# Building a graph-attention mask by two chains of element scatters into DRAM tables instead of one-hot matmuls

## Chip, cores and metric

The kernel runs on one core of a Trainium2 chip. The metric is the device time of one execution in microseconds (us); lower is better. The kernel before took 1035.47 us in the median of three executions (1035.47 to 1037.88).

## What is computed

A layer on 384 nodes with 1024 features. The layer norm of the input `x` goes to two branches whose results are added to `x`: a graph attention (16 heads of 64) with an additive mask, and a linear-attention mixer. Then a second layer norm feeds a mixture of eight experts, two per node. The change touches the attention's mask only:

```python
edge_index = jnp.stack([src, dst])          # 6144 edges, sorted by dst
w = jax.nn.softplus(edge_type_weights)      # four weights
mask = jnp.full((N, N), -jnp.inf)
mask = mask.at[src, dst].set(w[edge_type - 1])    # types 0 to 4; type 0 takes w[3]
diag = jnp.diagonal(mask)
mask = mask.at[idx, idx].set(jnp.where(jnp.isneginf(diag), w[3], diag))
scores = jnp.einsum('hnd,hmd->hnm', q2, k2) * scale + mask[None]
```

Where a pair (src, dst) occurs several times, one of its edges gives the weight: in both kernels the last one. The mask is needed for the first time by the scores of head 0.

## The kernel before

Five engines run hand-written instruction streams, which wait for each other by semaphores. TensorE (PE) does the matmuls, VectorE (DVE), ScalarE (ACT) and GpSimd (POOL) prepare operands and evict results, SyncE (SP) issues the weight loads. All products are made in three passes: a float32 operand is split in a high part (`hi`, on ACT) and a rest (`lo`, on DVE), and PE adds hi·hi, hi·lo and lo·hi.

The layer's weights come in 88 pieces of 128 output columns. SP fetches them two at a time (`fetch(n)` brings pieces 2n and 2n+1) into a ring of four, ACT's `hi(k)` and DVE's `lo(k)` (L1392) split piece k, and PE's `piece` (L962) or, for two pieces at once, `wide` (L975) uses it. The order of the pieces is the clock of the program:

- pieces 0 to 7, wide: the mixer's values. PE waits for `csum_ready` (L1005) before piece 4; DVE gives it with the copy at L1450.
- pieces 8 to 25: the mixer's queries and keys, a head's features between two pieces (loop over `h`, from L1050 on PE, L753 on ACT, L1495 on DVE, L553 on POOL). POOL forms the rest of the query features (`qf_lo`, L557) and, on every other turn, the normalised output (`mix_norm`, L563), for which DVE's `mix_out` (L1484) waits.
- `T_V` = 24, `V2` = 32, `T_Q` = 40, `Q2` = 48, `T_K` = 56, `K2` = 64: the attention's six projections, eight pieces each. The first of each pair gives `T_hi`, `T_lo` (DVE's `t_low`, L1471), which the second needs.
- from piece 68 the heads of the attention (L1193), which need the mask at L1664; then the output projections and the experts.

The mask is built between pieces 30 and 57. `EDGE_AT` (L51) names 24 pieces, and after each of them PE runs an `edge_slot` (L1097). The edges come in three batches of 2048. For each batch four slots transpose edge keys (384·src + dst) into a bank, so that DVE can find repeats (L1585), and four slots multiply one-hot matrices that DVE made (L1574, L1575) into three banks; the value is a power of two that tells batch, column and type. DVE reads the banks at L1647 and turns the numbers into weights in `edge_mask` (L1596), among the pieces of `T_K` and `K2`:

```python
if k in EDGE_SLOT:
    edge_slot(EDGE_SLOT[k])
```

SP also writes 32 zero blocks (24 of 512 KB, 8 of 1 MB) for the experts, each behind a fetch (L443 to L450).

Of the kernel before, what the change touches and what calls it, by code (L numbers as in the profile page):

```python
# [50 lines left out]
EDGE_AT = [T_V + 6, T_V + 7, *range(V2, T_Q, 2), *range(T_Q, T_K + 2)]  # L51
EDGE_SLOT = {k: s for s, k in enumerate(EDGE_AT)}
# [7 lines left out]
EDGE_STEPS = 26  # L60
MASK_STEPS = 14
# [3 lines left out]
def build(nc, x, edges, etw, bias, wall, wf, wr, br, wffn, bffn, yrows, out):  # L65
    rows = yrows
    y_dram = nc.dram_tensor("y_rows", (NE * C, DM), F32, kind="Internal").ap()
    b_dram = nc.dram_tensor("b_dram", (3, NE * 3 * KT, P), BF16, kind="Internal").ap()
    with ExitStack() as ctx:
# [3 lines left out]
        def sem(name):  # L73
# [61 lines left out]
        ecol = free_d[:, 0:3 * ET]  # L135
        ekey = free_d[:, 48:48 + ET]
        eval_ = free_d[:, 64:64 + ET]
        edup = free_d[:, 80:80 + ET]
        epow = free_d[:, 96:96 + ET]
        escale = free_d[:, 112:113]  # L140
        ejunk = free_d[:, 128:256]
        kb = free_d[:, 256:768].rearrange("p (b n) -> p b n", b=4)
        node_iota = free_d[:, 768:768 + N]
        hot_s, hot_d = ([m[:, i:i + 2 * N].bitcast(BF16).rearrange("p (b n) -> p b n", b=4) for m, i in ((free_d, f), (dflat, KT * N + f))]
                        for f in (1152, 1920))
        ecol_i = free_d[:, 2688:2688 + EB * 3 * ET].bitcast(I32).rearrange("p (b c) -> p b c", b=EB)
        zero16 = free_d[:, 2832:2832 + N // 2].bitcast(BF16)
        tab, tmp, diag = free_d[:, 0:N], free_d[:, N:2 * N], free_d[:, 2 * N:2 * N + P]
# [10 lines left out]
        norm = sb("norm", [P, 2, N])  # L159

# [45 lines left out]
        kb_ready = sem("kb_ready")  # L206
# [17 lines left out]
        ekey_turned = sem("ekey_turned")  # L224
        edup_done = sem("edup_done")
        hots_ready = sem("hots_ready")
        hots_used = sem("hots_used")
        mask_read = sem("mask_read")
        mask_steps = sem("mask_steps")
# [172 lines left out]
        def _(sp):  # L402
# [101 lines left out]
        def _(pool):  # L504
            pool.memset(zero[:, :], 0.0).then_inc(consts, 1)
# [29 lines left out]

            pool.memset(ones32, 1.0).then_inc(ones_ready, 1)
# [10 lines left out]

            def expert(g, e):

                pool.wait_ge(biased, g + 1)  # L550
                pool.tensor_copy(pick[:, :], picks[:, bass.ds(e, 1)].to_broadcast([P, P])).then_inc(pick_ready, 1)

            for h in range(H + 4):  # L553
                if h < H:

                    pool.wait_ge(qf_hi, h + 1)
                    pool.tensor_tensor(qf_s[h % 2][:, 1, :, :], qf[h % 2], qf_s[h % 2][:, 0, :, :].bitcast(F32), ALU.subtract).then_inc(qf_lo, 1)  # L557
                if h % 2 == 1 and h >= 5:
# [5 lines left out]
                if h == H:  # L564

                    pool.wait_ge(qf_lo, H)
                    pool.wait_ge(kv_full, H)
                    pool.iota(node_iota, pattern=[[1, N]], base=0, channel_multiplier=0,
                              allow_small_or_imprecise_dtypes=True).then_inc(edge_consts, 1)
                    pool.memset(zero16, 0.0).then_inc(edge_consts, 1)  # L570
                    for i in range(ET):

                        last = pool.memset(epow[:, i:i + 1], 2.0 ** (4 * i - 38))
                    last.then_inc(edge_consts, 1)
                    pool.memset(escale, 2.0 ** -120).then_inc(edge_consts, 1)
                    pool.dma_start(ecol_i, edges).then_inc(in_edges, 16)

            for m in range(EB):
                for j in range(4):

                    pool.wait_ge(ekey_ready, m + 1)
                    if m + j:
                        pool.wait_ge(ekey_turned, 4 * m + j)
                    for i in range(4):
                        last = pool.tensor_copy(kb[:, i, :], ekey[:, 4 * j + i:4 * j + i + 1].to_broadcast([P, P]))
                    last.then_inc(kb_ready, 1)
# [58 lines left out]
        def _(act):  # L645
# [25 lines left out]
            def qk_high(c, m):  # L671

                if c >= 2:
# [59 lines left out]
            def features(h):  # L733
# [3 lines left out]
                elif h >= 3:  # L737
                    act.wait_ge(qf_lo, h - 1)
                for i in range(4):
# [6 lines left out]
                if h % 2:  # L746
                    act.wait_ge(feat_done, h + 1)
                    if h >= 3:
                        act.wait_ge(mix_full, h - 1)
                    for g in range(2):  # L750
# [210 lines left out]
        def _(pe):  # L961
# [29 lines left out]
            pe.wait_ge(consts, 6)  # L991
            pe.wait_ge(xn_ready, NT)
            for i in range(KT):
                gp_take(pe, "xnT", i)
                for t in range(NT):
# [101 lines left out]
            def edge_slot(s):  # L1097

                m, j = s // 8, s % 8
                if s == 0:  # L1100
                    pe.wait_ge(edge_consts, 4)
                    pe.wait_ge(evicted, 4)
                    pe.wait_ge(gp_dve, gp_by[:gp["feat", 4 * H - 1] + 1].count("dve"))
                    for t in range(NT):
                        pe.matmul(bank[BANKS + t][:, 0:N], zero16[:, 0:P], zero16, start=True, stop=True)
                if j < 4:

                    pe.wait_ge(kb_ready, m * 4 + j + 1)
                    if m + j:
# [793 lines left out]
```

## Time and profile before

| | before |
|---|---|
| median of three executions | 1035.47 us |
| the profiled execution | 1036.86 us |
| its span | 1035.1 us |
| PE busy | 994.3 us (96%) |
| DVE, ACT, POOL busy | 775.6, 636.0, 148.5 us |
| mean granted clock of PE | 0.992 of full speed |

The span runs from the first to the last instruction of the program; 1.76 us lie around it. A busy PE is not PE at its peak: a matmul's row lasts until its result has drained, and the next one starts before that. What a matmul costs in a stream is read from start to start. In 40 slices of the span PE is at nine tenths or more in nearly all; the transfers fill the DMA engines at the start and in the experts (the second half), and little between.

### The profile page before, as it was taken

The page shows a single profiled execution, that of the slowest core. Times are in us where ns is not written, and L with a number is a line of the kernel's source. Part 1 is how long each engine was busy: PE and PEld are TensorE (multiplying, and loading weights), DVE is VectorE, ACT ScalarE, POOL GpSimd, SP SyncE. Part 2 cuts the span into 40 slices and gives each one's busy share as a digit, 9 for nine tenths or more (in the row PEclk, how much of TensorE's full clock was granted, in tenths as well). Part 3 has the DMA queues.
Part 4 walks back from the last instruction along what each step waited for, and adds up shares of the span by engine and source line. Part 5 has one row for each costly group of instructions (what it writes and reads, how often), then busy time and mean ns, then how long its engine had stood idle before and what let it go on. Part 6 is the DMA issues. An engine that isn't in the chain of part 4 may idle for free.

```text
span 1035.1 us, 15030 instructions
## 1 busy us (share of the span) xinstructions
PE 994.3 (96%) x5191; PEld 845.7 (82%) x5227; DVE 775.6 (75%) x1082; ACT 636.0 (61%) x826; POOL 148.5 (14%) x188
## 2 busy tenths in 40 slices
PE   4999999999999999989999899999999999999998
PEld 4898999888889899978888777787888878787775
DVE  7446878867585869767754788888878888788787
ACT  4357787523221233789962667777777777777772
POOL 3003242510001002243320300000000000000013
PEclk9999999999999999989999899999999999999999
DMA  8562332446555763211105399999999999999996
GB/s 314 170 184 82 103 107 78 125 137 178 164 154 166 214 190 123 82 41 41 42 1 209 140 352 356 369 382 387 354 384 365 378 372 368 377 353 382 372 347 228
DMA packets 140505, 237.31 MB, mean 229 GB/s; under 512 B 6908, under 2 KB 48124, under 8 KB 137892
## 3 DMA queue, kind: packets, MB, share of 16 engines
q1 hardware_dynamic: 135780, 225.91, 63.6%
q0 software_dynamic: 1760, 6.37, 1.6%
q10 hardware_dynamic: 2912, 4.34, 1.1%
q8 instruction: 31, 0.51, 0.2%
q14 instruction: 22, 0.18, 0.0%
HBM read 206.56 MB, written 30.03 MB: 229 GB/s over the span
## 4 chain that ended last, share of the span: by engine, by line
PE 80%; DVE 9%; ACT 7%; issue 2%; DMA 2%; POOL 0%; SPq 0%; DVEq 0%; ACTq 0%; POOLq 0%
PE bank L1320 36%; PE bank L969 5%; PE bank L971 5%; PE bank L970 5%; PE bank L983 4%; PE bank L985 4%; PE bank L984 4%; PE bank L1202 2%; DVE wlo L1395 2%; PE bank L1119 2%; ACT dense L744 2%; PE bank L1046 2%; PE bank L1216 2%; ACT dense L742 1%; PE bank L1307 1%
## 5 line engine op out<-in xcount | busy, mean ns | idle before, releaser
L1699 DVE TENSOR_TENSOR wlo<-raw,whi 128x2048 fp32r<-128x2048 f32 x72 | 164.8, 2290 | 28.3 <-ACT whi L870 28.0
L870 ACT ACTIVATE a_all<-raw 128x2048 fp32r<-128x2048 f32 x72 | 138.1, 1918 | 48.5 <-DMA raw<-in_wffn 27.6
L870 ACT ACTIVATE whi<-raw 128x2048 fp32r<-128x2048 f32 x72 | 137.9, 1916 | 43.2 <-DMA raw<-in_wffn 22.9
L1395 DVE TENSOR_TENSOR wlo<-raw,whi 128x1024 fp32r<-128x1024 f32 (+1 forms) x72 | 110.6, 1541 | 49.4 <-ACT whi L659 48.2
L659 ACT ACTIVATE whi<-raw 128x1024 fp32r<-128x1024 f32 (+1 forms) x72 | 89.0, 1242 | 90.5 <-PE bank L971 47.7
L969 PE MATMUL bank<-a_all,whi 128*128 128x384 f32 x320 | 109.5, 342 | 0.2 <-DVE t_all L1471 0.2
L1699 DVE TENSOR_TENSOR t_all<-raw,a_all 128x2048 fp32r<-128x2048 f32 x36 | 82.5, 2293 | 34.3 <-ACT a_all L870 34.1
L971 PE MATMUL bank<-a_all,wlo 128*128 128x384 f32 x320 | 107.2, 335 | 0.0
L970 PE MATMUL bank<-a_all,whi 128*128 128x384 f32 x320 | 107.1, 335 | 0.0
L1320 PE MATMUL bank<-a_all,xg 128*128 128x512 f32 x360 | 105.3, 406 | 1.2 <-DVE t_all L1699 1.2
L1320 PE MATMUL bank<-whi,t_all 128*128 128x512 f32 x288 | 100.3, 410 | 0.0
L1320 PE MATMUL bank<-whi,xg 128*128 128x512 f32 x288 | 98.3, 408 | 1.7 <-issue 1.7
L1320 PE MATMUL bank<-a_all,t_all 128*128 128x512 f32 x360 | 96.9, 391 | 0.6 <-DVE t_all L1773 0.6
L1699 DVE TENSOR_TENSOR a_all<-raw,a_all 128x2048 fp32r<-128x2048 f32 x36 | 82.4, 2289 | 10.3 <-ACT a_all L870 10.3
L1320 PEld LDWEIGHTS bank<-a_all,t_all 128*128 128x128 f32 x360 | 67.6, 188 | 15.4 <-DVE t_all L1699 1.0
L1320 PEld LDWEIGHTS bank<-a_all,xg 128*128 128x128 f32 x360 | 67.9, 189 | 14.7 <-DVE t_all L1699 1.4
L1320 PEld LDWEIGHTS bank<-whi,xg 128*128 128x128 f32 x288 | 54.3, 189 | 12.7 <-issue 1.9
L681 ACT ACTIVATE t_all<-bank,biases 128x384 fp32r<-128x384 f32 x24 | 14.0, 583 | 81.3 <-PE bank L971 81.3
L1320 PEld LDWEIGHTS bank<-whi,t_all 128*128 128x128 f32 x288 | 54.3, 189 | 10.8
L969 PEld LDWEIGHTS bank<-a_all,whi 128*128 128x128 f32 x320 | 60.1, 188 | 1.2 <-DVE t_all L1471 0.6
L970 PEld LDWEIGHTS bank<-a_all,whi 128*128 128x128 f32 x320 | 60.1, 188 | 0.0
L971 PEld LDWEIGHTS bank<-a_all,wlo 128*128 128x128 f32 x320 | 60.1, 188 | 0.0
(281 smaller groups left out, 2042.1 us busy)
## 6 DMA issues: line engine op xcount, KB each, us to landing
raw<-in_wffn SPq DMA_DIRECT2D x144, 512.0 KB
raw<-in_wffn SPq DMA_DIRECT2D x72, 1024.0 KB
raw<-in_wall SPq DMA_DIRECT2D x28, 1024.0 KB
raw<-in_wall SPq DMA_DIRECT2D x32, 512.0 KB
yrows<-zero SPq DMA_DIRECT2D x24, 512.0 KB, 7.0
y_rows<-zero SPq DMA_DIRECT2D x8, 1024.0 KB, 8.7
dense<-yrows SPq DMA_DIRECT2D x8, 512.0 KB, 8.0
y_rows<-dense ACTq DMA_DIRECT2D x16, 256.0 KB, 5.7
```

The lines of the kernel that those rows point to most:

```text
L659: act.activation(ring(whi, k), part(k), ACT.Copy).then_inc(hi_done, width(k))
L744: act.activation(dst, dst, ACT.Exp, scale=-1.0).then_inc(feat_exp, 1)
L870: act.activation(hi_ring[u % RAW], raw[:, u % RAW, :], ACT.Copy).then_inc(hi_done, 2)
L969: pe.matmul(dst, w_hi[:, c, :], rhs_hi[:, c, :], start=(c == 0), stop=False)
L970: pe.matmul(dst, w_hi[:, c, :], rhs_lo[:, c, :], start=False, stop=False)
L971: last = pe.matmul(dst, w_lo[:, c, :], rhs_hi[:, c, :], start=False, stop=(c == KT - 1))
L983: pe.matmul(out4, x_hi[:, c, tok], w_hi[:, c, :, :], start=(first and c == 0), stop=False)
L984: pe.matmul(out4, x_hi[:, c, tok], w_lo[:, c, :, :], start=False, stop=False)
L985: ins = pe.matmul(out4, x_lo[:, c, tok], w_hi[:, c, :, :], start=False, stop=(last and c == 3))
L1320: last = pe.matmul(bank[b][:, :].rearrange("p (j n) -> p j n", j=4), lhs[:, c, x_part, :], w[:, c, :, :], start=False, stop=(final and c = ...
L1395: dve.tensor_tensor(ring(wlo, k), part(k), ring(whi, k).bitcast(F32), ALU.subtract).then_inc(lo_done, width(k))
L1699: dve.tensor_tensor(lo_ring[u % RAW], raw[:, u % RAW, :], hi_ring[u % RAW].bitcast(F32), ALU.subtract)\
```

## The change

The mask is built in DRAM. Two tables of 384·384 floats (and 128 places for edges that are dropped) are first filled: table 1 with -1e30, table 0 with -1e30 and `w[3]` on the diagonal. Edges are cut in 48 chunks of 128. Table 0 takes chunks 0 to 23, table 1 chunks 24 to 47. One `put(i)` on POOL issues two indirect DMAs of 128 single floats, one for each table, and each waits for both of the `put` before. So a later chunk overwrites an earlier one. Within a chunk DVE finds the repeats (`repeats`, 48 steps) and sends all but the last of a pair to the spare places. At the end POOL loads both tables and DVE's `merge_masks` takes table 1 where it has an edge, otherwise table 0.

For `repeats` every partition needs all 6144 keys in a row: DVE computes the keys in the start, PE transposes them once, POOL writes them to DRAM (24 KB) and loads them back into all partitions (3.1 MB into `t_all`). The steps of `repeats` stand in DVE's stream before the mixer's loop and after its first turn. Eight `put`s stand in POOL's mixer loop, sixteen after it. PE's `edge_slot`s, the one-hot matrices and `edge_mask` go. SP's zero blocks start eight fetches later.

```diff
-EDGE_AT = [T_V + 6, T_V + 7, *range(V2, T_Q, 2), *range(T_Q, T_K + 2)]
+CHUNKS = EB * ET
...
+        keys = t_all[:, :].bitcast(F32)
...
-                z = n - RAW
+                z = n - 3 * RAW
...
         def _(pool):
+            pool.dma_start(edge_i, edges.rearrange("p b (v c) -> p b v c", v=3)).then_inc(in_edges, 16)
...
+            pool.memset(init, NEG).then_inc(init_neg, 1)
+            pool.memset(found, NEG).then_inc(init_neg, 1)
...
+            pool.wait_ge(ekey_copied, 1)
+            pool.dma_start(key_dram.rearrange("a (c p) -> (a c) p", c=CHUNKS), ekeyT).then_inc(keys_out, 16)
+            pool.wait_ge(keys_out, 16)
+            pool.dma_start(keys, key_dram.to_broadcast([P, CHUNKS * P])).then_inc(keys_in, 16)
...
+            def put(i):
+
+                if i == 0:
+                    pool.wait_ge(init_out, 32)
+                    pool.wait_ge(eidx_ready, 2)
+                else:
+                    for table in range(2):
+                        pool.wait_ge(mask_put[table], 16 * i)
+                for table in range(2):
+                    c = table * CHUNKS // 2 + i
+                    pool.indirect_dma_start(out=m_dram[table], out_offset=bass.IndirectOffsetOnAxis(ap=eidx[:, c:c + 1].bitcast(U32), axis=0),
+                                            in_=eval_[:, c:c + 1], in_offset=None).then_inc(mask_put[table], 16)
...
+                    if h % 2:
+                        put(h // 2)
...
+            for i in range(H // 2, CHUNKS // 2):
+                put(i)
+            for table, dst in enumerate((mask8[:, :, :], found)):
...
+                pool.dma_start(dst, m_dram[table][0:N * N, :].rearrange("(t p n) a -> p t (n a)", t=NT, p=P)).then_inc(mask_in[table], 16)
...
+                if i == 3:
+                    pe.wait_ge(ekey_copied, 1)
...
-                if k in EDGE_SLOT:
-                    edge_slot(EDGE_SLOT[k])
...
             link(last)
+            dve.wait_ge(in_edges, 16)
+            link(dve.tensor_copy(edge_f, edge_i))
+            dve.scalar_tensor_tensor(out=key3, in0=es, scalar=float(N), in1=ed, op0=ALU.mult, op1=ALU.add).then_inc(ekey_ready, 1)
             inverse_std(0)
...
             lo(0)
+            dve.wait_ge(ekey_turned, 1)
+            dve.tensor_copy(ekeyT, bank[7][0:CHUNKS, 0:P]).then_inc(ekey_copied, 1)
...
+            def repeats(first, last):
+
+                dve.wait_ge(keys_in, 16)
+                for c in range(first, last):
+                    dve.scalar_tensor_tensor(out=ejunk, in0=keys[:, c * P:(c + 1) * P], scalar=ekey[:, c:c + 1], in1=later[:, :],
+                                             op0=ALU.is_equal, op1=ALU.mult, accum_out=edup[:, c:c + 1]).then_inc(edup_done, 1)
+                    dve.wait_ge(edup_done, c + 1)
...
             lo(4)
+            repeats(0, 14)
             dve.wait_ge(csum_full, 1)
             dve.tensor_copy(small[:, 136:144], bank[5][:, 0:NE]).then_inc(csum_ready, 1)
...
+            repeats(14, 28)
             lo(8)
             lo(9)
+            weights_of_edges()
+            repeats(28, 34)
...
+            repeats(34, 42)
...
+                if h == 0:
+                    repeats(42, CHUNKS)
+                    places()
...
+                if k == K2 + 1:
+                    merge_masks()
```

`weights_of_edges` computes the 6144 weights (11 small steps) and table 0's diagonal (3 steps); `places` makes the addresses (4 small steps); `merge_masks` is three operations on 128x1152 elements with two inputs each. ACT waits for `edup_done` before it overwrites the parts of `t_all` that hold keys.

On DVE, before the mixer's loop, there stood between the split of piece 4 and that of pieces 8 to 11 (`small` is `csum`, `x_tok` the input with the bias added):

```order
L1395 TENSOR_TENSOR wlo<-raw,whi 128x2048
L1450 COPY small<-bank 128x8
L1395 TENSOR_TENSOR wlo<-raw,whi 128x2048
L1456 TENSOR_TENSOR x_tok<-bank,x_tok 128x512 x6
L1395 TENSOR_TENSOR wlo<-raw,whi 128x1024 x4
```

and with the change (L1399 is the split, L1464 a step of `repeats`, L1507 the copy of `csum`, L1513 the bias):

```order
L1399 TENSOR_TENSOR wlo<-raw,whi 128x2048
L1464 SCALAR_TENSOR_TENSOR norm,mask<-t_all,mask,later 128x128 x14
L1507 COPY small<-bank 128x8
L1399 TENSOR_TENSOR wlo<-raw,whi 128x2048
L1513 TENSOR_TENSOR x_tok<-bank,x_tok 128x512 x6
L1464 SCALAR_TENSOR_TENSOR norm,mask<-t_all,mask,later 128x128 x14
L1399 TENSOR_TENSOR wlo<-raw,whi 128x1024 x2
```

Fourteen steps that wait for the keys stand ahead of the copy for which PE waits before piece 4. On POOL, the end of the mixer's loop was (L557 is `qf_lo`, L563 `mix_norm`, L576 the load of the edges, L585 the spreading of keys for the slots):

```order
L557 TENSOR_TENSOR t_all<-dense,t_all 128x768 x2
L563 TENSOR_TENSOR mo<-mo,norm 128x384
L568 IOTA dense 128x384
L570 MEMSET dense 128x384
L573 MEMSET dense 128x1 x16
L575 MEMSET dense 128x1
L576 DMA dense<-in_edges 128x144
L563 TENSOR_TENSOR mo<-mo,norm 128x384 x2
L585 COPY dense<-dense 128x128 x48
```

and is now (L587 is `qf_lo`, L575 a scatter of `put`, L595 `mix_norm`):

```order
L587 TENSOR_TENSOR t_all<-dense,t_all 128x768 [waits qf_hi] x2
L575 DMA mask_rows<-mask 147584x1 [waits mask_put1,mask_put0]
L575 DMA mask_rows<-mask 147584x1
L595 TENSOR_TENSOR mo<-mo,norm 128x384 [waits norm_inv,mix_done]
L600 MEMSET dense 128x384 [waits kv_full,qf_lo]
L595 TENSOR_TENSOR mo<-mo,norm 128x384 [waits norm_inv,mix_done] x2
L575 DMA mask_rows<-mask 147584x1 [waits mask_put1,mask_put0]
L575 DMA mask_rows<-mask 147584x1
```

Two scatters now stand between `qf_lo` and `mix_norm`, and the last pair of rows repeats 16 times before POOL can go on to the attention.

## Rows read from the trace of the kernel before

**Rows 1.** The page's second part: transfer rate in 40 equal slices of the span.
```profile
GB/s 314 170 184 82 103 107 78 125 137 178 164 154 166 214 190 123 82 41 41 42 1 209 140 352 356 369 382 387 354 384 365 378 372 368 377 353 382 372 347 228
```
**Rows 2.** Busy time by stretch: us, then each engine's, PEclk, DMA share, GB/s.
```profile
68.00:202.40 134.40, 130.93 (x914) 120.75 (x914) 102.92 (x169) 102.51 (x211) 43.23 (x23) 1.00 0.33 98
...
219.60:409.70 190.10, 184.36 (x1036) 166.20 (x1035) 134.56 (x314) 52.49 (x61) 17.59 (x47) 1.00 0.57 167
...
442.00:468.00 26.00, 22.10 (x105) 18.68 (x106) 17.26 (x43) 20.75 (x50) 12.47 (x10) 0.87 0.11 41
```
**Rows 3.** Groups of PE's instructions, 219.6 to 409.7: count, busy us, mean ns, idle before.
```profile
L1119 PE MATMUL bank<-dense 128*128 128x384 bf16 x144 | 25.5, 327 | 2.6 <-DVE dense L1575 2.6
```
**Rows 4.** Timeline of PE in one hot slot and one key slot: start, us, instruction.
```profile
251.89 2.12 PE L1119 MATMUL bank<-dense 128*128 128x384 bf16 x12
253.72 0.53 PE L983 MATMUL bank<-whi,t_all 128*128 128x512 f32 x1
...
280.50 0.60 PE L1112 MATMUL bank<-ident,dense 128*128 128x128 f32 x4
280.85 0.42 PE L969 MATMUL bank<-a_all,whi 128*128 128x384 f32 x1
281.11 0.34 PE L970 MATMUL bank<-a_all,whi 128*128 128x384 f32 x1
281.29 0.34 PE L971 MATMUL bank<-a_all,wlo 128*128 128x384 f32 x1
```
**Rows 5.** PE's waits from 219.6 to 409.7: total us, times, longest.
```profile
PE bank L969 <- DVE t_all L1471: 2.2, 2, 1.3
```
**Rows 6.** Timeline before the mixer's loop: POOL's last step, DVE's copy of csum.
```profile
17.79 0.35 POOL L542 CAST dense<-dense 128x192 f32<-128x192 bf16 x1
...
37.36 0.17 DVE L1450 COPY small<-bank 128x8 f32<-128x8 f32 x1 [6.12 <-PE bank L1025]
```
**Rows 7.** Timeline of PE: the start of piece 4.
```profile
38.97 0.48 PE L983 MATMUL bank<-whi,a_all 128*128 128x512 f32 x1
```
**Rows 8.** Timeline of DVE: a small step; two steps of the search for repeats.
```profile
213.62 0.17 DVE L1549 CAST dense<-dense 128x48 f32<-128x48 int32 x1
...
221.33 0.35 DVE L1585 SCALAR_TENSOR_TENSOR dense<-bank,dense,later 128x128 f32<-128x128 f32 x1
...
221.72 0.35 DVE L1585 SCALAR_TENSOR_TENSOR dense<-bank,dense,later 128x128 f32<-128x128 f32 x1
```
**Rows 9.** DMAs that POOL issues: KB, median us to landing; scatters' issue, ns min/median/max.
```profile
yrows<-mo,posi POOLq DMA_INDIRECT x6, 8.4
dense<-in_edges POOLq DMA_DIRECT2D x1, 72.0 KB, 4.9
...
L628 POOL DMA_INDIRECT yrows<-mo,posi x6: 957/960/2848, 581.8 to 590.9; - x6
```
**Rows 10.** Timeline of DVE in the second turn of the mixer's loop.
```profile
75.10 1.23 DVE L1395 TENSOR_TENSOR wlo<-raw,whi 128x1024 fp32r<-128x1024 f32 x1 [0.52 <-ACT whi L659]
...
78.28 0.56 DVE L1518 SCALAR_TENSOR_TENSOR dense<-bank,dense 128x384 f32<-128x384 f32 x1 [0.38 <-ACT dense L744]
```
**Rows 11.** Timeline of POOL's normalisation and DVE's mix_out: a middle turn, the last.
```profile
168.05 1.01 POOL L563 TENSOR_TENSOR mo<-mo,norm 128x384 f32<-128x384 f32 x1
...
172.28 0.56 DVE L1485 TENSOR_SCALAR norm<-bank 64x384 f32<-64x384 f32 x1
...
202.20 0.56 DVE L1485 TENSOR_SCALAR norm<-bank 64x384 f32<-64x384 f32 x1 [0.71 <-POOL mo L563]
...
206.30 1.14 DVE L1471 SCALAR_TENSOR_TENSOR t_all<-bank,biases,t_all 128x384 fp32r<-128x384 f32 x2
...
211.07 1.01 POOL L563 TENSOR_TENSOR mo<-mo,norm 128x384 f32<-128x384 f32 x1 [5.89 <-DVE norm L1492]
```
**Rows 12.** Timeline of POOL and DVE at piece 65 (K2 + 1).
```profile
399.93 3.51 POOL L599 TENSOR_TENSOR a_all<-mo,a_all 128x1536 fp32r<-128x1536 f32 x1 [62.58 <-ACT a_all L771]
...
399.97 4.54 DVE L1395 TENSOR_TENSOR wlo<-raw,whi 128x1024 fp32r<-128x1024 f32 x1
```

More of the change, by code:

```diff
@@ L67, in build @@
     y_dram = nc.dram_tensor("y_rows", (NE * C, DM), F32, kind="Internal").ap()
+    m_dram = [nc.dram_tensor(f"mask_rows{i}", (N * N + P, 1), F32, kind="Internal").ap() for i in range(2)]
+    key_dram = nc.dram_tensor("edge_keys", (1, CHUNKS * P), F32, kind="Internal").ap()
     b_dram = nc.dram_tensor("b_dram", (3, NE * 3 * KT, P), BF16, kind="Internal").ap()
@@ L159, in build @@
         norm = sb("norm", [P, 2, N])
+        ejunk, off_diag = norm[:, 0, 0:P], norm[:, 1, 0:P]
         qk = [t_all[:, i * 4 * N:(i + 1) * 4 * N].rearrange("p (m a n) -> p m a n", m=2, a=2) for i in range(2)]
@@ L567, in _ @@
                     pool.wait_ge(kv_full, H)
-                    pool.iota(node_iota, pattern=[[1, N]], base=0, channel_multiplier=0,
-                              allow_small_or_imprecise_dtypes=True).then_inc(edge_consts, 1)
                     pool.memset(zero16, 0.0).then_inc(edge_consts, 1)
[L571 to L586, printed above, removed]
+            for i in range(H // 2, CHUNKS // 2):
+                put(i)
+            for table, dst in enumerate((mask8[:, :, :], found)):
+                for done in range(2):
+                    pool.wait_ge(mask_put[done], 8 * CHUNKS)
+                pool.dma_start(dst, m_dram[table][0:N * N, :].rearrange("(t p n) a -> p t (n a)", t=NT, p=P)).then_inc(mask_in[table], 16)
             def split2_lo(c):
@@ L991, in _ @@
             pe.wait_ge(consts, 6)
+            pe.wait_ge(ekey_ready, 1)
+            pe.transpose(bank[7][0:CHUNKS, 0:P], ekey, ident[:, :]).then_inc(ekey_turned, 1)
             pe.wait_ge(xn_ready, NT)
@@ L1095, in _ @@
                                             last.then_inc(gp_full, 1)
[L1097 to L1109, printed above, removed]
-                        pe.wait_ge(edup_done, m * EDGE_STEPS + (8 + 4 * j if j else 0))
-                    for i in range(4):
-                        last = pe.transpose(bank[7][:, i * P:(i + 1) * P], kb[:, i, :], ident[:, :])
-                    last.then_inc(ekey_turned, 1)
-                else:
-                    pe.wait_ge(hots_ready, m * 4 + j - 3)
-                    for i in range(4):
-                        for t in range(NT):
-                            last = pe.matmul(bank[BANKS + t][:, 0:N], hot_s[j % 2][:, i, t * P:(t + 1) * P], hot_d[j % 2][:, i, :],
-                                             start=False, stop=True, skip_group_check=True)
-                    last.then_inc(hots_used, 1)
             for k in starts:
@@ new lines, in places, with merge_masks @@
+            def places():
+                dve.wait_ge(edge_consts, 1)
+                link(dve.tensor_scalar(edrop, edup, 0.0, trash, ALU.is_gt, ALU.mult))
+                link(dve.tensor_scalar(ekeep, edup, 0.0, None, ALU.is_equal))
+                link(dve.tensor_tensor(ekeep, ekeep, ekey, ALU.mult))
+                dve.tensor_tensor(eidx, ekeep, edrop, ALU.add).then_inc(eidx_ready, 2)
+            def merge_masks():
+                for table in range(2):
+                    dve.wait_ge(mask_in[table], 16)
+                dve.scalar_tensor_tensor(out=mask8[:, :, :], in0=found, scalar=NEG, in1=mask8[:, :, :],
+                                         op0=ALU.is_equal, op1=ALU.mult).then_inc(merged, 1)
+                dve.scalar_tensor_tensor(out=init, in0=found, scalar=NEG / 2, in1=found, op0=ALU.is_gt, op1=ALU.mult).then_inc(merged, 1)
+                dve.wait_ge(merged, 2)
+                dve.tensor_tensor(mask8[:, :, :], mask8[:, :, :], init, ALU.add).then_inc(merged, 1)
+                dve.wait_ge(merged, 3)
@@ L1526, in _ @@
             invert(KT - 1, 1)
[L1528 to L1559 removed]
+            dve.wait_ge(b_out, 32)
             def evict2(k):
@@ L1578, in edge_after @@
-            def edge_after(m, j):
-                if j < 4:
-                    dve.wait_ge(ekey_turned, m * 4 + j + 1)
-                    for i in range(4):
-                        c = 4 * j + i
-                        edge_step(dve.scalar_tensor_tensor(out=ejunk, in0=bank[7][:, i * P:(i + 1) * P], scalar=ekey[:, c:c + 1],
-                                                           in1=later[:, :], op0=ALU.is_equal, op1=ALU.mult, accum_out=edup[:, c:c + 1]))
-                if j == 3:
-                    edge_step(dve.tensor_scalar(edup, edup, 0.0, None, ALU.is_equal))
-                    edge_step(dve.tensor_tensor(eval_, eval_, edup, ALU.mult))
-                    assert steps[0] == (m + 1) * EDGE_STEPS, steps[0]
-                    edge_hots(m, 0)
-                if j == 7 and m + 1 < EB:
-                    edge_keys(m + 1)
```

137 lines of the change are left out of this document (49 added, 88 removed).

## The prediction, made before the changed kernel ran

> **What bounds the kernel now.** I read the page's slices first, then busy time by stretch, then PE's timeline, its waits, and the few transfers and steps that resemble what the change adds. In the mixer's loop PE is busy for 130.9 of 134.4 us, and in the stretch from the first edge slot to the first head for 184.4 of 190.1 us [rows 2]; DVE, the next busiest there, has 134.6. So both stretches last as long as PE's own stream, an instruction taken out of PE is time off the end, and a wait put into PE is time on it that nothing gives back. DMA has room: 0.33 busy in the first, 0.57 in the second.
>
> **What the change removes.** Between pieces 30 and 57 go 12 hot slots, 12 key slots and three clearing matmuls. A hot slot takes PE from 251.89 to 253.72, 1.83 us for 12 matmuls; a key slot 280.50 to 280.85, 0.35 us [rows 4]. 12 x 1.83 = 22.0, 12 x 0.35 = 4.2, three matmuls at 1.83/12 make 0.5. The waits for one-hot matrices, 2.6 us, go too [rows 3]. The first matmul of the piece behind a slot takes 0.26 us to the next one, where the following takes 0.18 [rows 4]; with some 0.1 for each of 24 slots that is 2.4. Late next is what remains between projections: Q2 and K2 wait for the last `t_low` of the one before, the longer of the two for 1.3 us [rows 5]; slots now cover part of such waits at V2 and Q2, so I give back 1.0. Sum: 22.0 + 4.2 + 0.5 + 2.6 + 2.4 - 1.0 = **30.7 us off**. DVE's one-hot and `edge_mask` work goes as well and counts nothing, as DVE is not the bound there; POOL's spreading of keys likewise.
>
> **What it adds, in order of time.**
> 1. The start. PE idles until the norm is ready, so what stands ahead of it counts in full. DVE gets a copy of 144 columns and a step on 48 ahead of the norm and the copy of the turned keys behind the first split. A 48-wide step takes 0.17 us [rows 8]; with the waits between them the three make about 0.9. PE's transpose fits its idle time, and the load of the edges took 4.9 us after its issue [rows 9], so it is there before the statistics end. **+0.9.**
> 2. The keys. POOL is free at 17.79 + 0.35 = 18.1 [rows 6]. The key write lands 4.9 us later if it takes what the load of the edges took [rows 9]: 23.1. The load back has that latency once more and 3.1 MB behind it. The trace has no such broadcast. At the best rate of the slices, 387 GB/s, 3.1 MB take 8.1 us, at the rate of the second slice, 170, 18.5 [rows 1]. Zero blocks leave this stretch, but two weight fetches stay. I take 10.5, nearer the fast end, since the DMA engines were not full in that slice: the keys are there at 23.1 + 4.9 + 10.5 = 38.5, between 33 (a shorter latency) and 46.5. Now 14 steps at 0.39 us (221.33 to 221.72 [rows 8]), 5.5, stand ahead of the copy of `csum`, 0.17. DVE idles 6.12 us before that copy today [rows 6], room for the steps but not for the wait. PE begins piece 4 at 38.97 [rows 7], with the shift 39.9; the copy would be done and seen at 38.5 + 5.9 = 44.4. **+4.5**, from 0 to 12.5. By the Trainium skill's "DMA: Bandwidth & Descriptors", section on the anatomy of one DMA on GpSimd's path, a DMA costs about 2.0 us plus its bytes over 436 GB/s: an estimate of 2.1 us for the write and 9.2 for the load puts the keys at 29.4, and this term would be 0; no run here shows that rate.
> 3. The clock. In 442 to 468 the granted clock was 0.87 with PE busy for 22.1 of 26 us [rows 2]: part of it at the lower of the two levels after a thinly filled stretch. A stall of several us may do that once. As 0.13 of 26 us is 3.4 us, I take a third: **+1.2**, from 0 to 3.4.
> 4. The other 34 steps and the weights. They stand in DVE's idle time up to the loop, where pieces come every 4 to 8 us. In the first turn six steps (2.4) and the four of `places` (0.9) stand ahead of the second turn's split. DVE idles 0.52 before that and twice 0.38 in the turn, of which [rows 10] shows one, so 2.0 remain, and they go on through `qf_lo` to PE's mixer matmuls. **+2.0**, 0 to 3.3.
> 5. The eight `put`s in the loop. One issues two scatters. Issuing took 0.96 us at best, 2.85 at worst [rows 9], so a `put` is 2.2 to 6.0 with the gaps. `mix_norm` follows it. In a middle turn it ends at 169.06 and is wanted at 172.28: 3.2 us of room for a 2.5 us `put`. In the last turn DVE already waits 0.71 us for it, and behind `mix_out` stands the `t_low` of 206.30, for which PE waits before piece 28 [rows 11]. **+2.5** once, 2.2 to 6.0.
> 6. Zero blocks. They move eight fetches back; the last eight fall between pieces 72 and 87, where the slices show 41 GB/s [rows 1]. Nothing waits for them before the experts. **0.**
> 7. The sixteen `put`s after the loop. Each round waits for the landing of the one before: an issue, 1.3, and a landing near 4.9, with a wake 6.3 to 6.5; 16 x 6.5 = 104. From 223 (POOL's last `mix_norm` ends at 212.1 [rows 11], 10 to 11 later by the terms above) that is 327, and 8 for two loads gives 335. DVE wants the tables at piece 65, today near 399 [rows 12], then 399 - 30.7 + 10 = 378. Hidden; the cover, 43 us, is gone when a round takes over 9.2 us.
> 8. The merge. Three operations on 1152 elements with two inputs: a split of 1024 takes 1.23 us [rows 10], so about 1.3 each, 3.9. POOL runs a 3.51 us operation at that place, and DVE's 1.23 us split beside it took 4.54 [rows 12]. So DVE evicts piece 65 about 7 us later than its end, and PE wants the bank for piece 67 after one piece, 24 matmuls at 0.17 to 0.18 us [rows 4], 4.2. **+2.5**, 0 to 3.3.
>
> Sum: -30.7 + 0.9 + 4.5 + 1.2 + 2.0 + 2.5 + 2.5 = -17.1. The profiled execution took 1036.86 (its span 1035.1 and 1.76 around it), which gives 1019.8. The median of the executions shown is 1.4 lower, so the forecast is **1018 us**.
>
> **Rivals.**
> - *Keys early.* The broadcast shares nothing and lands before 34: terms 2 and 3 vanish, 1018 - 5.7 = 1012. For it speaks that zero blocks leave the stretch and the page's best slices carry over twice the second's rate [rows 1]; against it two latencies of 4.9 us.
> - *Keys late.* They all come from the same 24 KB of DRAM, and no row shows such reading. At 46.5 the stall is 12.5 and the clock term 3.4: 1018 + 10 = 1028.
> - *Puts stretched.* Each takes 6.0 us, as the slowest scatter of today twice. Five middle turns then overrun their 3.2 us of room by 2.8, 14 us, and the last costs 3.5 more: 1018 + 17.5 = 1035.5, no change. For it: one issue in six took 2.85 us; against it: the median of the six is 0.96. A rule of the Trainium skill bears on it, "GPSIMD Engine Reference", section 1: the engine's port to SBUF is shared with VectorE, with contention for instructions with two SBUF inputs. The 4.54 us of [rows 12] agree, and DVE's splits in the loop are such instructions.
> - *The chain becomes the bound (slower).* If a round of scatters takes 1.3 us and the longest kind of landing that the trace has for a scatter, 8.4 in the median [rows 9], with contended issues 10.9 in all, then 223 + 16 x 10.9 + 8 = 405, against 378. DVE waits at piece 65, PE behind it, 27 us: 1018 + 27 = 1045. It decides from 9.2 us a round. For it: the only indirect writes in the trace took that long. Against it: they carried 512 KB each, beside full-rate weight loads; these carry 512 bytes in a stretch with DMA 0.57 busy.
>
> **How the numbers follow.** Chances: the forecast 0.44, keys early 0.22, keys late 0.15, puts stretched 0.08, the chain 0.11. The first three are faster by over 0.3% (3.1 us, about what a measurement of this kernel tells from no change): 0.81. Same: the stretched puts, 0.08. Slower: 0.11. The low end is the gain with the start and half of terms 4, 5 and 8, 1036.9 - 30.7 + 0.9 + 3.5 - 1.4 = 1009; the high end takes keys late with the upper ends of terms 5 and 8, 1028 + 4 = 1032. That leaves out the last two rivals and no more.
>
> **What would show it.** Right: no matmul on the old slots, and the stretch from piece 31 to the first head near 159 us instead of 190, with one wait at each projection's start; PE idle before piece 4 by some 4 us until DVE's copy of `csum`; scatter rounds of 6 to 7 us that end near 335; merges of over 1.3 us beside POOL. Wrong: if PE waits at piece 67 for tens of us (the chain), if the mixer's loop is longer by over 5 us (puts), if the stall before piece 4 is over 10 us or absent (keys), or if pieces 31 to 67 get no shorter because DVE or the fetches take PE's place there.

## The result, and the profile after

| | before | after |
|---|---|---|
| median of four executions each | 1036.24 us | 1020.08 us (1017.28 to 1024.56) |
| ratio, 95% interval | | 0.9847 [0.9827, 0.9866] |
| the profiled execution, its span | 1036.86, 1035.1 us | 1020.46, 1018.7 us |
| PE, DVE, POOL busy | 994.3, 775.6, 148.5 us | 969.2, 725.7, 200.5 us |

1.5% faster; the forecast was 1018. No matmul of an edge slot is left, and the first head's scores begin at 392.25 instead of 409.72. What the change costs is seen in PE's timeline, first matmul of piece 4, of the mixer's first head, of piece 28 and of piece 67:

```profile
43.21 0.47 PE L1010 MATMUL bank<-whi,a_all 128*128 128x512 f32 x1 [1.33 <-DVE small L1507]
...
90.39 0.79 PE L1077 MATMUL bank<-t_all,xg 128*128 128x384 f32 x3 [2.25 <-DVE xg L1568]
...
215.20 0.45 PE L996 MATMUL bank<-a_all,whi 128*128 128x384 f32 x1 [2.26 <-DVE t_all L1531]
...
386.30 0.49 PE L996 MATMUL bank<-t_all,whi 128*128 128x384 f32 x1 [2.73 <-DVE dense L1598]
```

Piece 4 answers to [rows 7]: 4.24 us later. Only 1.33 us of that is PE's wait, where the prediction's sign was some 4: in this execution the program was already 2.4 us late at its first piece (20.77 against 18.37). In runs 2, 4, 6 and 7 below, which started earlier, the wait was 3.4 to 3.7 us. The reason for it stands in DVE's timeline, together with what leads to the waits before pieces 28 and 67:

```profile
37.25 0.35 DVE L1464 SCALAR_TENSOR_TENSOR norm<-t_all,mask,later 128x128 f32<-128x128 f32 x1 [3.35 <-DMA t_all<-edge_keys]
...
42.79 0.17 DVE L1507 COPY small<-bank 128x8 f32<-128x8 f32 x1
...
210.92 0.56 DVE L1546 TENSOR_SCALAR norm<-bank 64x384 f32<-64x384 f32 x1 [3.22 <-POOL mo L595]
...
377.58 1.35 DVE L1497 SCALAR_TENSOR_TENSOR mask<-dense,mask 128x1152 f32<-128x1152 f32 x1
378.85 4.67 DVE L1499 SCALAR_TENSOR_TENSOR dense<-dense 128x1152 f32<-128x1152 f32 x1
383.55 2.04 DVE L1501 TENSOR_TENSOR mask<-mask,dense 128x1152 f32<-128x1152 f32 x1
```

The first of the 14 repeat steps waits for the keys, and the copy of `csum`, for which PE waits, ends their row [rows 6]. At 210.92 DVE waits for POOL's multiplication 3.22 us, where it waited 0.71 [rows 11]. The merge's middle step takes 4.67 us, its first, of the same size, 1.35. POOL's timeline shows both causes, and the last load of a table:

```profile
207.49 1.01 POOL L575 DMA_INDIRECT mask_rows<-mask  x1 [0.16 <-issue]
208.81 0.96 POOL L575 DMA_INDIRECT mask_rows<-mask  x1 [0.30 <-issue]
209.80 1.01 POOL L595 TENSOR_TENSOR mo<-mo,norm 128x384 f32<-128x384 f32 x1
...
355.72 0.80 POOL L607 DMA_DIRECT2D dense<-mask_rows  x1
377.87 4.43 POOL L620 TENSOR_TENSOR a_all<-mo,a_all 128x1536 fp32r<-128x1536 f32 x1 [21.35 <-ACT a_all L798]
```

The two scatters of a `put` stand for 2.3 us ahead of the multiplication, and POOL's 4.43 us operation lies beside the merge's slow step. Of the transfers, the view of DMA issues says (KB, us to landing; the last line is that of the 48 scatters, shortest, median, longest):

```profile
t_all<-edge_keys POOLq DMA_DIRECT2D x1, 3072.0 KB, 12.6
edge_keys<-mask POOLq DMA_DIRECT2D x1, 24.0 KB, 4.2
...
DMA to landing us min/median/max: 2.1/5.8/8.1
```

The sixteen rounds behind the loop took 8.35 us each, from 221.25 to the issue of the first load at 354.92, not 6.5. There are 13.5 us in hand, as the second table landed at 364.1 (issued at 355.72, 8.4 us to landing) and DVE takes it at 377.58.

Behind two of the four waits the clock fell. Busy time by stretch of the changed kernel, as in [rows 2] (the column after POOL's is the granted clock):

```profile
40.00:50.00 10.00, 8.67 (x46) 7.33 (x47) 9.62 (x29) 1.79 (x4) 0.00 (x0) 1.00 0.50 174
210.00:220.00 10.00, 7.74 (x35) 7.42 (x35) 8.92 (x12) 1.52 (x2) 2.85 (x4) 0.83 0.25 75
380.00:390.00 10.00, 7.27 (x33) 6.95 (x32) 9.12 (x6) 2.39 (x4) 6.45 (x3) 0.83 0.20 32
```

The clock has two levels, 2.4 and 1.2 GHz; 0.83 over 10 us is 3.4 us at the lower one, behind the waits before pieces 28 and 67, and nothing of it (1.00) behind the wait before piece 4.

### The profile page after: what moved, and what is told of

Its sections match the earlier page's. It is cut to its first block, busy times and chain, and to the rows that moved or that the text cites. A ratio compares the mean times of both kernels' runs of the same rounds, so it can differ in the third digit from the quotient of the medians.

```text
span 1018.7 us, 14515 instructions
## 1 busy us (share of the span) xinstructions
PE 969.2 (95%) x5033; PEld 832.3 (82%) x5033; DVE 725.7 (71%) x934; ACT 637.6 (63%) x826; POOL 200.5 (20%) x179
## 4 chain that ended last, share of the span: by engine, by line
PE 79%; DVE 6%; ACT 6%; DMA 4%; issue 2%; POOL 1%; SPq 1%; DVEq 0%; ACTq 0%; POOLq 0%
PE bank L1324 37%; PE bank L996 6%; PE bank L998 6%; PE bank L997 6%; PE bank L1010 4%; PE bank L1012 4%; PE bank L1011 4%; PE bank L1205 3%; PE bank L1077 2%; ACT dense L769 2%; PE bank L1219 2%; PE bank L1311 1%; PE bank L1231 1%; DVE wlo L1399 1%; DMA raw<-in_wffn 1%
## 5 line engine op out<-in xcount | busy, mean ns | idle before, releaser
L1399 DVE TENSOR_TENSOR wlo<-raw,whi 128x1024 fp32r<-128x1024 f32 (+1 forms) x72 | 106.1, 1478 | 65.5 <-ACT whi L680 65.1
L1324 PEld LDWEIGHTS bank<-a_all,xg 128*128 128x128 f32 x360 | 67.9, 189 | 14.7 <-DVE t_all L1667 1.4
L581 POOL CAST pick<-picks 128x128 bf16 (+1 forms) x8 | 11.9, 1490 | 310.9 <-PE bank L1316 310.9
L575 POOL DMA_INDIRECT mask_rows<-mask x48 | 54.4, 1133 | 93.5 <-DMA mask_rows<-mask 84.7
```

The costliest lines, as they stand in the source:

```text
L575: pool.indirect_dma_start(out=m_dram[table], out_offset=bass.IndirectOffsetOnAxis(ap=eidx[:, c:c + 1].bitcast(U32), axis=0), in_=eval_[:, ...
L1324: last = pe.matmul(bank[b][:, :].rearrange("p (j n) -> p j n", j=4), lhs[:, c, x_part, :], w[:, c, :, :], start=False, stop=(final and c = ...
L1399: dve.tensor_tensor(ring(wlo, k), part(k), ring(whi, k).bitcast(F32), ALU.subtract).then_inc(lo_done, width(k))
```

## The experiments

Every run is the changed kernel with the edit shown, timed beside the kernel before on the same chip. Single executions of the changed kernel spread over 7 us, so where an edit is worth some 2 us the verdict rests on its place in the trace.

**1. All edge work left out.** The load of the edges, keys, repeats, scatters, tables and merge go; the mask is one constant.

```diff
-            repeats(34, 42)
+            dve.memset(mask8[:, :, :], NEG).then_inc(merged, 3)
+            dve.wait_ge(merged, 3)
...
-                    if h % 2:
-                        put(h // 2)
...
-                if k == K2 + 1:
-                    merge_masks()
```

> All edge work is left out (load, keys, repeats, scatters, table loads, merge; the mask is one constant), the rest is the changed kernel. Theory: the prediction's gain of 30.7 us is right and everything that the changed kernel lost again comes from edge work: 1036.9 - 30.7 = 1006 (ratio 0.970), the first head's scores near 378 instead of 392, no PE wait before pieces 28 and 67. Rival: the slots were worth less, some 25, and the new work costs less than its waits look: 1011 or more.

1005.54 us, ratio 0.9698 [0.9678, 0.9719]; the profiled spans differ by 1035.1 - 1004.5 = 30.6. The first head begins at 377.60, and PE's waits (total us, times, longest) from 16 to 395 are

```profile
PE bank L968 <- DVE t_all L1490: 2.7, 2, 1.4
PE bank L1045 <- DVE xg L1528: 1.7, 2, 1.3
PE bank L982 <- DVE t_all L1490: 1.4, 1, 1.4
...
```

that is, the waits at the projections' starts and in the mixer that remain in every version, and nothing before pieces 4, 28 and 67. Up to the first head the removal gains 409.72 - 377.60 = 32.1 us, 1.4 more than the 30.7 of the terms; 1.5 of it are lost again behind the first head; the next section says where. This trace is the base line:

```profile
39.20 0.48 PE L982 MATMUL bank<-whi,a_all 128*128 128x512 f32 x1
...
84.42 2.68 PE L1045 MATMUL bank<-t_all,xg 128*128 128x384 f32 x12 [0.39 <-DVE xg L1528]
...
225.02 0.47 PE L982 MATMUL bank<-whi,t_all 128*128 128x512 f32 x1 [1.37 <-DVE t_all L1490]
...
377.60 1.83 PE L1173 MATMUL bank<-xg 64*128 64x384 f32 x9
```

In the changed kernel piece 4 is 43.21 - 39.20 = 4.0 late against it, the first mixer matmul 90.39 - 84.42 = 6.0, piece 32 235.09 - 225.02 = 10.1, the first head 392.25 - 377.60 = 14.7.

**2. The put behind the multiplication.**

```diff
-                    if h % 2:
-                        put(h // 2)
                 if h % 2 == 1 and h >= 5:
...
                     pool.tensor_tensor(moT[:, c, :], moT[:, c, :], norm[:, c % 2, :], ALU.mult).then_inc(mix_norm, 1)
+                if h < H and h % 2:
+                    put(h // 2)
```

> In POOL's loop the put goes behind the multiplication of mix_norm. Theory: the put ahead of it made the last turn late; PE's wait of 2.26 us before piece 28 falls to about 0.2, and the 3.4 us at the lower clock behind it go too, 2.1 to 3.8 us less: 1017 to 1018.5. Rival: the wait has another cause (POOL's own multiplication beside DVE, or DVE), and it stays: 1020.5; or the put now holds the next turn's qf_lo, and PE waits in the mixer: 1022 or more.

1018.45 us, 0.9832 [0.9813, 0.9852]. DVE and POOL at the end of the loop, and PE at piece 28:

```profile
207.35 1.00 POOL L593 TENSOR_TENSOR mo<-mo,norm 128x384 f32<-128x384 f32 x1
208.51 1.01 POOL L575 DMA_INDIRECT mask_rows<-mask  x1 [0.16 <-issue]
209.83 0.96 POOL L575 DMA_INDIRECT mask_rows<-mask  x1 [0.30 <-issue]
...
211.17 1.02 POOL L593 TENSOR_TENSOR mo<-mo,norm 128x384 f32<-128x384 f32 x1
...
208.46 0.56 DVE L1546 TENSOR_SCALAR norm<-bank 64x384 f32<-64x384 f32 x1 [0.71 <-POOL mo L593]
...
210.80 2.49 DVE L1399 TENSOR_TENSOR wlo<-raw,whi 128x1024 fp32r<-128x1024 f32 x1
...
213.99 0.44 PE L996 MATMUL bank<-a_all,whi 128*128 128x384 f32 x1 [0.98 <-DVE t_all L1531]
```

DVE's wait is back at 0.71, so the put was the cause. PE's wait falls to 0.98, not to 0.2: the next multiplication now lies beside DVE's split, which takes 2.49 instead of 1.23. No lower clock follows. Piece 32 is 2.8 us earlier than in the changed kernel, though piece 4 was no earlier.

**3. The merge one piece earlier.**

```diff
-                if k == K2 + 1:
+                if k == K2:
                     merge_masks()
```

> The merge one piece earlier, ahead of the eviction of piece 64. Theory: its second step took 4.67 us because POOL's 4.43 us operation ran beside it; at 372 POOL is idle, the three steps take 1.3 + 1.3 + 1.3 to 2.0, PE's wait of 2.73 us before piece 67 and the 3.4 us at the lower clock behind it go: 2.7 to 4.4 less, 1016 to 1018. Rival: the step is slow by its own form (both inputs the same address), it takes 4.7 us there as well and the wait moves to piece 66: 1020.5.

1013.94 us, 0.9796 [0.9769, 0.9823]. The three steps on DVE:

```profile
371.36 1.35 DVE L1497 SCALAR_TENSOR_TENSOR mask<-dense,mask 128x1152 f32<-128x1152 f32 x1
372.62 1.35 DVE L1499 SCALAR_TENSOR_TENSOR dense<-dense 128x1152 f32<-128x1152 f32 x1
374.01 1.36 DVE L1501 TENSOR_TENSOR mask<-mask,dense 128x1152 f32<-128x1152 f32 x1
```

The slow step was slow by its neighbour: 1.35 without POOL beside it. PE's wait before piece 67 and the lower clock there are gone. In this execution the keys also came 1.9 us earlier, by chance.

**4. Scatters one after the other in the last four rounds.**

```diff
                 for table in range(2):
+                    if table and i >= CHUNKS // 2 - 4:
+                        pool.wait_ge(mask_put[0], 16 * i + 16)
```

> In the last four of the sixteen rounds behind the loop the second table's scatter waits for the first one's landing, about 6.8 us more each, 27 in all. Theory: the chain has 13 us of slack (tables in DRAM read back at 364.1, merge begun at 377.6), so the merge begins 14 later, PE waits for it before piece 67, and the time is 1034. Rival: nobody waits for the tables as closely as that (the merge can slip until the first head's scores at 392), then under 1024.

1021.05 us, 0.9851 [0.9833, 0.9869], and no test of the slack: the scatters on POOL were

```profile
336.50 0.96 POOL L577 DMA_INDIRECT mask_rows<-mask  x1 [5.71 <-DMA mask_rows<-mask]
339.38 0.96 POOL L577 DMA_INDIRECT mask_rows<-mask  x1 [1.93 <-DMA mask_rows<-mask]
345.76 0.96 POOL L577 DMA_INDIRECT mask_rows<-mask  x1 [5.42 <-DMA mask_rows<-mask]
348.62 0.96 POOL L577 DMA_INDIRECT mask_rows<-mask  x1 [1.91 <-DMA mask_rows<-mask]
```

The idle time before each is the wait for the one before it: a scatter alone in flight takes 6 to 7 us or some 3 with its issue, mostly in turn, so the chain grew by 7 us only, half of the slack, and no wait changed.

**5. The first 14 repeat steps behind the bias.**

```diff
-            repeats(0, 14)
             dve.wait_ge(csum_full, 1)
...
-            repeats(14, 28)
+            repeats(0, 28)
```

> The first 14 repeat steps go behind the copy of csum, the split of pieces 6 and the addition of the bias; 28 steps then stand in one row. Theory: piece 4 waits for the landing of the keys only through those 14 steps, so it begins near 39.5 instead of 43.2 and the time falls by 3.1 to 3.7, to 1017. Rival: DVE is late anyway (28 steps are 11 us, and the splits of pieces 8 and 9 stand behind them), PE waits before piece 8 for what it saved: 1020.

1020.23 us, 0.9847 [0.9831, 0.9864]: the rival. The copy of `csum` came at 39.02, waiting for PE alone as in [rows 6], and piece 4 did not wait. But further on PE waited for DVE:

```profile
57.67 0.41 PE L996 MATMUL bank<-a_all,whi 128*128 128x384 f32 x1 [0.47 <-DVE wlo L1399]
67.82 0.41 PE L996 MATMUL bank<-a_all,whi 128*128 128x384 f32 x1 [1.58 <-DVE t_all L1525]
```

and the first mixer matmul came at 90.21 after a wait of 2.18, where the changed kernel has 90.39. DVE is busy for 30.3 of the 34 us from 42 to 76 here: the steps find no room behind piece 4, only another wait.

**6. The zero blocks back.**

```diff
-                z = n - 3 * RAW
+                z = n - RAW
```

> Only the place of the zero blocks is undone: they stand where they stood before. Theory (term 6 and the word on the second slice in term 2): two of the blocks, 1 MB in all, fall into the broadcast of the keys (24 to 37); 1 MB at 240 to 300 GB/s is 3.5 to 4.2 us, so the keys land near 41 and piece 4 begins near 47: 1024. Rival: the broadcast is bound by its own reading of 24 KB, not by bytes moved; then the keys stay at 37 and the time at 1020.5.

1024.50 us, 0.9877 [0.9855, 0.9899]. The broadcast took

```profile
t_all<-edge_keys POOLq DMA_DIRECT2D x1, 3072.0 KB, 13.6
```

where it took 12.2 to 13.3 with the blocks away and the write at its place, and the write 5.2 where that took 4.1 to 4.7. The keys landed at 38.7, 1.5 later than in the changed kernel and not 4, and piece 4 began at 44.69. So neither theory holds as written: the broadcast shares little with the blocks, and the expected 1024 was met for another reason. The other 2.8 us by which the first mixer matmul comes late (94.70 against 90.39) go with a granted clock of 0.60 from 43.5 to 52, behind the wait.

**7. Four more rounds.**

```diff
-            for i in range(H // 2, CHUNKS // 2):
+            for i in range(H // 2, CHUNKS // 2 + 4):
                 put(i)
...
-                    c = table * CHUNKS // 2 + i
+                    c = table * CHUNKS // 2 + min(i, CHUNKS // 2 - 1)
```

> Four rounds more behind the loop, each a repeat of the last round (same places, same values, so the tables do not change). The serial scatters of the run before it took only 7 us in all and told nothing. Here four rounds of 8.4 make 33.6. Theory: the chain has 13 us of slack, the rest comes out: the merge begins at 377.6 + 20, PE waits before piece 67 for 20 more, 1040, slower than the kernel before. Rival: the tables are not on PE's path that closely: under 1030.

1032.22 us, 0.9957 [0.9941, 0.9973]. DVE and PE at piece 67:

```profile
394.02 2.19 DVE L1497 SCALAR_TENSOR_TENSOR mask<-dense,mask 128x1152 f32<-128x1152 f32 x1 [12.61 <-DMA dense<-mask_rows]
...
399.59 0.69 PE L996 MATMUL bank<-t_all,whi 128*128 128x384 f32 x1 [12.27 <-DVE dense L1598]
```

The chain is on PE's path as soon as the slack is used up. PE's wait grew by 9.5 us, not by 20, for three reasons in the traces: PE was itself 3.8 us later at piece 64 in this execution; the loads landed 5.9 us after their issue, not 9.2; and the merge, begun later, no longer lay beside POOL's long operation. The kernel stayed 3.5 us below the one before, so the sign that the expectation gave was wrong, and its size.

**8. The last repeat steps in DVE's idle time.**

```diff
             lo(12)
+            repeats(34, 39)
             qk_low(0, 1)
-            repeats(34, 42)
+            repeats(39, 47)
...
                     qk_low(h // 2 + 1, h % 2)
+                if h == 0:
+                    repeats(47, CHUNKS)
+                    places()
```

(and the two calls behind the first turn's features go).

> The last repeat steps fill DVE's idle time: five ahead of the second q and k split, eight behind it, the last one and places ahead of the features of the first turn instead of behind them. Theory (term 4): the 2.25 us that PE waits before the first mixer matmul go back to the 0.4 of before, 1018.5. Rival: ahead of the features they hold ScalarE and DVE as much: PE waits the same 2 us one step earlier, 1020.5.

1016.39 us, 0.9817 [0.9792, 0.9841]. The first mixer matmul:

```profile
88.89 1.32 PE L1077 MATMUL bank<-t_all,xg 128*128 128x384 f32 x6 [0.35 <-DVE xg L1569]
```

The wait of 2.25 is gone, and none has come in its place. The time fell by 3.7, more than the 2 of the wait; in the profiled execution the clock did not fall behind piece 28 either, which this edit does not explain.

**9. The keys ahead of the bias splits** on POOL:

```diff
+            pool.wait_ge(ekey_copied, 1)
+            pool.dma_start(key_dram.rearrange("a (c p) -> (a c) p", c=CHUNKS), ekeyT).then_inc(keys_out, 16)
+            pool.wait_ge(keys_out, 16)
+            pool.dma_start(keys, key_dram.to_broadcast([P, CHUNKS * P])).then_inc(keys_in, 16)
...
             pool.wait_ge(in_small, 16 * 7)
```

> POOL writes and broadcasts the keys ahead of the three splits of the experts' bias instead of behind them. Theory: only the landing of the keys and the 14 steps set the start of piece 4; the key write goes out at 17.5 instead of 18.7 to 20.1, the keys land near 35 instead of 37, piece 4 begins 2 earlier, and the time falls by about 2 to 1018. Rival: the broadcast then runs beside more of the first weight fetches and lands at 37 all the same, or the turns of DVE behind piece 4 give the 2 us back as in the run with the steps behind: 1020.

1018.94 us, 0.9831 [0.9812, 0.985]. The keys landed at 33.0 and piece 4 no longer waited. But PE's turn of the bias waited for POOL's first split, which is now behind the keys:

```profile
28.62 0.85 PE L1049 MATMUL bank<-ident,dense 128*128 128x128 f32 x6 [1.33 <-POOL dense L555]
```

The first mixer matmul comes at 88.14, 2.25 earlier than in the changed kernel and 2.0 earlier than in run 4 (90.14), which started its first piece as early (18.70, here 18.86).

**10. Runs 2, 3 and 8 together.**

> The changed kernel with mix_norm ahead of the put, the merge at piece 64 and the spread repeat steps together. Theory: the three waits are separate places of PE's own stream, and their removal adds up: 1020.3 - 2.0 - 4.4 - 2.0 = 1012 (ratio 0.977), no PE wait over 1.4 us between the first mixer matmul and the first head. Rival: a wait that goes comes back at the next place, as with the first 14 steps: 1015 or more.

1009.40 us (five executions, 1007.44 to 1009.90), 0.9738 [0.9723, 0.9754]. PE's waits from 20 to 395:

```profile
PE bank L996 <- DVE t_all L1531: 3.7, 3, 1.4
PE bank L1077 <- DVE xg L1569: 1.7, 2, 1.3
PE bank L1010 <- DVE small L1507: 1.5, 1, 1.5
PE bank L1010 <- DVE t_all L1531: 1.4, 1, 1.4
...
```

Against run 1 there are two more waits, 0.98 before piece 28 (in the first line) and 1.5 before piece 4. The granted clock was 1.00 in both stretches that are shown above at 0.83. The waits add up, and to more than the expected sum: at the first head this run is 392.25 - 381.85 = 10.4 ahead of the changed kernel, where 8.4 were expected. At piece 28 it gains 2.8 and not 2.0, as the clock's part had been counted too low there, and 1.1 is a piece 4 that came earlier in this execution (42.08), for which no edit of the run accounts.

**11. The same with four more edits**: the keys as in run 9, ten steps ahead of `csum`, the edges loaded by SP, and their two steps on DVE behind the norm.

```diff
+                sp.dma_start(edge_i, edges.rearrange("p b (v c) -> p b v c", v=3)).then_inc(in_edges, 16)
...
-            pool.dma_start(edge_i, edges.rearrange("p b (v c) -> p b v c", v=3)).then_inc(in_edges, 16)
...
-            repeats(0, 14)
+            repeats(0, 10)
...
-            repeats(14, 28)
+            repeats(10, 28)
```

> The same with the keys ahead of the bias splits, the edges loaded by SP behind x (their two steps and the turn of the keys then stand behind the norm), and ten instead of 14 steps ahead of the copy of csum. Theory: piece 4 begins near 39.5 instead of 42 to 43, nothing takes it back since the later steps fill idle time, 1012 - 3 = 1009, near the 1005.5 of the kernel without edge work. Rival: DVE has too little idle time between 39 and 75 for 38 steps, PE waits there again: 1011 or more.

1008.73 us (1006.72 to 1009.97), 0.9733 [0.9717, 0.975]. Piece 4 does not wait any more, but the turn of the bias does, 1.47 us, and the first head begins at 380.91 against 381.85 in run 10. The two runs cannot be told apart by their times. Run 10 is the smaller edit; both are 1% below the changed kernel and 2.6 to 2.7% below the one before.

## Why the prediction was right, and where its terms were off

**The gain.** 30.7 forecast. Run 1 gains 32.1 up to the first head and 30.6 over the whole span (1035.1 - 1004.5), so that the agreement of the whole is in part luck. The slots and the waits for one-hot matrices cost in the trace of before what the terms say, and the waits at the projections' starts grew from 1.0, 0.8 and 1.3 to 1.37, 1.37 and 1.32, 0.9 in all, as the 1.0 given back had it. That leaves the slower start of the pieces behind the slots, estimated at 2.4, as the term that was most likely too small; no run separates it.

The 1.5 us behind the first head (1004.5 - 377.6 against 1035.1 - 409.7) go with the clock and with no work that the change adds. From the first matmul of the experts to the one behind PE's last wait of over 0.5 us run 1 takes 432.9 us (565.58 to 998.49), before 430.2 (598.87 to 1029.07), run 10 430.6 (570.06 to 1000.66). In both runs PE waits 3.2 to 3.3 us late in the experts, before 944.96 and 949.79; only in run 1 did the granted clock fall behind that wait:

```profile
940.00:960.00 20.00, 16.71 (x67) 12.92 (x65) 11.11 (x7) 10.71 (x8) 0.00 (x0) 0.83 0.81 294
...
945.00:965.00 20.00, 16.77 (x75) 13.18 (x77) 13.05 (x8) 12.69 (x10) 0.00 (x0) 1.00 0.93 322
```

The first line is of run 1, the second of run 10. The clock fell there in ten of the twelve traces after the change (not in runs 8 and 10) and not in the one of before, where PE's wait is 1.71. Whether the change makes the fall likelier one trace of before cannot tell, and what makes up the 1.2 us that run 1 gains between the first head and the experts is not shown.

**The start and the keys** (terms 1 and 2, together 5.4): 4.0 against run 1. The forecast had the keys at 38.5; the first step that waits for them began at 37.25. The write went out 2.0 us later than the forecast had it (20.11), but the write and the broadcast were shorter (4.2 for 4.9, 12.6 for 4.9 + 10.5). POOL issues the filling of table 1, 576 KB, 0.6 us behind the broadcast; the forecast did not count it, and no run shows what it costs the keys. In the eight traces in which piece 4 waits, it begins 5.96 to 6.00 us after the first step that waits for the keys, wherever that is (35.37 to 41.33, 36.06 to 42.02, 37.25 to 43.21, 38.73 to 44.69): 14 steps of some 0.39, the copy and the way to PE, forecast as 5.9. So the start costs nothing by itself as long as the keys are later. By itself it was 2.4 us in the profiled execution, as the third load of x landed late (its statistics began at 9.23, at 7.6 to 8.2 in runs 1 to 4), and 0.3 to 1.8 in the other runs with unchanged edge work. Both rivals on the keys missed: with the unmoved write they landed between 35.4 and 38.7, never before 34 nor near 46.5. The estimate from the Trainium skill's "DMA: Bandwidth & Descriptors" (anatomy of one DMA on GpSimd's path) was 2.1 us for the write and 9.2 for the load; the rows of all runs have 4.1 to 5.5 and 11.5 to 13.6. By the estimate the stall would have been 0; the measurement decides.

**The clock** (term 3, 1.2): the term that was mis-sized most for its size, and put in the wrong place. The forecast looked for it behind piece 4. There it came in three of five executions with a wait of 2.4 to 3.7 us (runs 6, 7 and 8, not 2 and 4) and in none of three with 0.9 to 1.5. Behind the wait of 2.7 us or more at piece 67 it came in all eight executions that had it, behind the 2.2 us at piece 28 in seven of eight (not in run 8), and behind the 2.2 us at the first mixer matmul in four of eight (runs 3, 5, 6 and 7; not in the changed kernel itself); where these waits were shorter or gone, never. In the changed kernel that is twice 3.4 us at the lower level, some 1.9 each by the difference to run 1: 3.7.

**The second turn** (term 4, 2.0): 6.0 - 4.0 = 2.0, and run 8 takes it away.

**The puts in the loop** (term 5, 2.5): 2.2 of wait in the last turn, nothing in the middle turns, as said; with the clock 10.1 - 6.0 = 4.1. The rival of stretched puts did not come: the sixteen issues in the loop took 0.96 to 1.07 us. The contention of which the Trainium skill's "GPSIMD Engine Reference", section 1, speaks (a port shared with VectorE's two-input instructions) showed itself in POOL's tensor operations instead: the merge's 4.67 against 1.35 and the split's 2.49 in run 2.

**The zero blocks** (term 6): nothing waits for them at their new place. Run 6 shows what they cost at the old one.

**The rounds** (term 7): a round takes 8.35, not 6.5. The second scatter's issue begins 1.7 us after the first one's on average, not 1.3, as some first issues took up to 2.51; and the next round begins 6.7 after that, not 5.0 to 5.2, as a scatter takes 5.8 us in the median to land, not 4.9. The rounds ended at 354.9 and not 327, the tables were there at 364.1 and not 335, and the slack was 13.5 and not 43. The conclusion held by less than 1 us a round (13.5/16 = 0.84). The rival that the chain becomes the bound had its mechanism right (run 7), and it came much closer than its 0.11 said.

**The merge** (term 8, 2.5): 2.7 of wait and the clock behind it, 14.7 - 10.1 = 4.6; cause shown by run 3.

In sum, the costs were forecast as 13.6 and were 14.7 at the first head; two errors of some 1.4 (keys) and 2.5 (clock) went against each other. The gain was 1.4 larger than forecast up to there, and the part behind the first head 1.1 longer (1018.7 - 392.25 against 1035.1 - 409.72). So the places of the waits were forecast rightly, all but the clock's; that the total came within 2 us owes something to errors that cancel.

## What to carry to other kernels

When a change takes work from the engine that bounds, price the removed instructions from start to start, and then look for each wait that the new work leaves in that engine's stream: here four waits of 1 to 3 us, a late start and the lower clock behind two of the waits ate nearly half of the gain (14.7 of 32.1 us), and moving three small pieces of code gave most of it back. A step that waits for a DMA should not stand ahead of a step that the bound engine waits for, and a two-input operation on VectorE not beside a tensor operation on GpSimd (run 3). But moving a step helps only where its engine has idle time: 14 steps moved out of one wait came back as another and left the next as it was.

## What the runs showed of the hardware

A scatter of 128 single floats lands some 2 us after its issue or some 5 to 8 us after it (2.1, 5.8 and 8.1 us are the shortest, the median and the longest of the 48 in the changed kernel). Alone in flight it does so mostly in turn (run 4), with the same places and values as in a pair. What decides it was not tried.
